# Moving the PSUM evictions of the q products, and of k and v of batch 1, to one unit later in an attention stage

### Which function is being tuned?

```python
x = x + xattn(layernorm(x), ctx, ctx, ctx)            # gelu(x ctx^T) * (x ctx^T) @ ctx
xn = layer_norm(layernorm(x), norm_w, norm_b)
q = xn @ Wq                                           # (2, 512, 512): 8 heads of 64
k, v = split(xn @ Wkv)                                # one head of 64, shared
sim = einsum('bhid,bjd->bhij', q * 64 ** -0.5, k)
out = einsum('bhij,bjd->bhid', softmax(sim), v)
x = x + layer_norm(merge_heads(out) @ Wo, out_norm_w, out_norm_b)
x = x + moe(layernorm(x))                             # 8 experts, top 2
```

### What was edited?

On ScalarE the two halves of each q eviction move from the units u and u+1 to u+1 and u+2, where u is the unit of the product; on VectorE from u+1 and u+2 to u+2 and u+3. The evictions of k and v of batch 1 move from unit 35 to 36 on both engines, and the transposes of v from TensorE's unit 37 to 38. The products stay where they are, and so does the wait of the first transpose of normalised rows (L1389, called in unit 22 of batch 0) for the last q eviction.

```diff
@@ ScalarE, unit u
                     for r in range(2):
-                        for p in q_at(u - r):
+                        for p in q_at(u - 1 - r):
                             q_hi(b, p, (r,))
...
-                    if b == 0 and u == KV_AT:
+                    if b == 0 and u == KV_AT + 1:
                         k_hi(1)
@@ VectorE, unit u
                     for r in range(2):
-                        for p in q_at(u - 1 - r):
+                        for p in q_at(u - 2 - r):
                             q_lo(b, p, (r,))
...
-                    if b == 0 and u == KV_AT:
+                    if b == 0 and u == KV_AT + 1:
                         k_lo(1)
@@ TensorE, unit u
                     if b == 0 and u == KV_AT:
                         k_and_v(1)
-                    if b == 0 and u == KV_AT + 2:
+                    if b == 0 and u == KV_AT + 3:
                         v_turn(1)
```

### What did one profiled run look like?

The page is one execution under the profiler, slowest core; times in us unless marked ns, Lnnn a source line. Parts: engine busy times, 40 slices in busy tenths (PEclk is TensorE's granted clock), DMA queues, the critical chain, the costliest instruction groups (busy, mean ns, idle before and its releaser), DMA issues.

```text
span 1351.9 us, 18180 instructions
## 1 busy us (share of the span) xinstructions
PE 1315.1 (97%) x6075; PEld 1083.0 (80%) x6075; DVE 870.2 (64%) x1174; ACT 682.5 (50%) x943; POOL 398.8 (30%) x338
## 2 busy tenths in 40 slices
PE   6999999999999999999999898999999999999997
PEld 5888888888888888888886676787888888888886
DVE  5644444444485444444445857877999999999994
ACT  3333333333344333333335757752878877877874
POOL 2222222222255222222223626727322222112211
PEclk9999999999999999999999999998999999999999
DMA  7223222222222222222210000323435841466300
GB/s 257 94 104 106 101 93 93 93 93 93 94 94 94 94 102 106 101 93 93 93 63 0 1 1 0 133 87 133 133 100 189 304 150 27 150 217 216 91 9 1
DMA packets 51065, 138.39 MB, mean 102 GB/s; under 512 B 5440, under 2 KB 5952, under 8 KB 51008
## 3 DMA queue, kind: packets, MB, share of 16 engines
q1 hardware_dynamic: 45776, 127.17, 26.1%
q0 software_dynamic: 5232, 10.50, 3.8%
HBM read 223.63 MB, written 10.22 MB: 173 GB/s over the span
## 4 chain that ended last, share of the span: by engine, by line
PE 91%; DVE 5%; ACT 2%; issue 1%; DMA 0%; POOLq 0%; SPq 0%; ACTq 0%
PE bank L1381 28%; PE bank L1383 28%; PE bank L1382 28%; PE bank L1389 4%; DVE activated L1155 1%; DVE probT_lo L1162 1%; PE bank L1541 1%; PE bank L1613 1%; ACT prob L806 1%; PE bank L1542 1%; DVE q_o L1099 0%; ACT probT_hi L800 0%; DVE gu_lo L1082 0%; DMA x_res<-in_x 0%; PE bank L1643 0%
## 5 line engine op out<-in xcount | busy, mean ns | idle before, releaser
L475 POOL TENSOR_TENSOR ctxN_lo<-ctxN_raw,ctxN_hi 128x512 fp32r<-128x512 f32 x128 | 165.3, 1291 | 505.3 <-DVE ctxN_hi L984 505.3
L990 DVE TENSOR_TENSOR hid<-bank,activated 128x512 f32<-128x512 f32 x128 | 88.4, 691 | 277.8 <-ACT activated L683 277.8
L683 ACT ACTIVATE activated<-bank 128x512 f32<-128x512 f32 x128 | 76.6, 598 | 361.3 <-PE bank L1383 361.3
L1381 PE MATMUL bank<-xT_hi,ctxT_lo 128*128 128x512 f32 x512 | 200.5, 392 | 2.1 <-DVE ctxT_lo L977 2.1
L1382 PE MATMUL bank<-xT_lo,ctxT_hi 128*128 128x512 f32 x512 | 199.8, 390 | 0.0
L1383 PE MATMUL bank<-xT_hi,ctxT_hi 128*128 128x512 f32 x512 | 199.7, 390 | 0.0
L1381 PE MATMUL bank<-ctxN_hi,hidT_lo 128*128 128x512 f32 x512 | 199.4, 389 | 0.1
L1383 PE MATMUL bank<-ctxN_hi,hidT_hi 128*128 128x512 f32 x512 | 199.2, 389 | 0.0
L1382 PE MATMUL bank<-ctxN_lo,hidT_hi 128*128 128x512 f32 x512 | 199.2, 389 | 0.0
L1082 DVE TENSOR_TENSOR gu_lo<-raw,gu_hi 128x2048 fp32r<-128x2048 f32 x69 | 156.4, 2292 | 10.1 <-ACT gu_hi L743 4.9
L1381 PE MATMUL bank<-gu_hi,xT_lo 128*128 128x512 f32 x376 | 149.0, 396 | 1.3 <-issue 0.5
(11 more groups left out here) (237 smaller groups left out, 2408.6 us busy)
## 6 DMA issues: line engine op xcount, KB each, us to landing
raw<-in_gate_up SPq DMA_DIRECT2D x69, 1024.0 KB
ctxT_raw<-in_ctx_turned SPq DMA_DIRECT2D x64, 512.0 KB, 3.7
ctxN_raw<-in_ctx_rows SPq DMA_DIRECT2D x64, 512.0 KB, 4.6
wo_raw<-in_gate_up SPq DMA_DIRECT2D x23, 1024.0 KB
xn<-in_down SPq DMA_DIRECT2D x23, 1024.0 KB
x_res<-in_down SPq DMA_DIRECT2D x23, 1024.0 KB
out_x<-x_res SPq DMA_DIRECT2D x8, 256.0 KB, 2.5
xn_rows<-xn SPq DMA_DIRECT2D x8, 256.0 KB, 2.3
```

The lines of the kernel that those rows point to most:

```text
L475: nc.gpsimd.tensor_tensor(ctxN_lo[:, k % 2, :], ctxN_raw[:, (k // 2) % 2, k % 2, :], f32(ctxN_hi[:, k % 2, :]), ALU.subtract).then_inc(ctx ...
L683: nc.scalar.activation(activated[:, k % 2, :], X1[k % 2][:, :], ACT.Gelu_apprx_tanh).then_inc(gelu_done, 1)
L990: V.tensor_tensor(hid[:, k % 2, :], X1[k % 2][:, :], activated[:, k % 2, :], ALU.mult).then_inc(hid_done, 1)
L1381: nc.tensor.matmul(out_ap, l_lo, r_hi, start=start and i == 0, stop=False)
```

### How fast was the old version?

| | |
|---|---|
| median of three executions | 1352.54 us (1350.85 to 1353.61) |
| profiled execution | 1353.64 us, span 1351.9 us, mean granted clock 0.995 |
| attention stage | 722.8 us (first scores) to about 890 us (last eviction of a head output) |
| busy share of the span | PE 97%, DVE 64%, ACT 50%, POOL 30% |
| evictions of q | ACT 16, median 592 ns; DVE 16, median 689 ns |

### What was predicted before the run?

It took no attention-stage engine as full for long: TensorE, VectorE or ScalarE leads by unit, so only waits count. Losses 0.7 + 0.3 + 1.7 - 0.3 = 2.4 us, plus 0.3 for the clock, gave 1355.2 us, range 1353.0 to 1357.6.

### What happened to the run time?

The kernel needs nearly the same time, 0.27% more.

The changed kernel took 1356.57 us (median of ten, 1353.64 to 1357.91) beside 1353.47 us for the kernel before (median of ten, 1350.49 to 1354.07): ratio 1.0027, 95% interval 1.0018 to 1.0035, so 3.1 us slower. The profiled execution took 1355.39 us, its span 1353.6 us, mean granted clock 0.994. The whole program varies by 3 to 5 us between executions of one kernel, so the places of the loss are better read inside the attention stage. Its first score product starts at 722.84 us before and at 721.16 us after, though nothing ahead of it was changed.

The account below looks back on a forecast made before the run.

Parts of the forecast that it names:

- three outcomes: Whole kernel's time: faster by over 0.2% (chance 0.10), within 0.2% (0.43), slower by over 0.2% (0.47).
- sixteen moved evictions: Attention stage: the change adds and removes no work, only moves sixteen short evictions; only waits opened or closed count.
- Pair 1 of batch 0: Attention stage: both engines' evictions leave ScalarE's 3.30 us hole, return two units later; one VectorE eviction, 0.7 us, lost.
- The wait for bank 7: Unit 22, batch 0: transposes wait for pair 3's last q_lo some 2.7 us instead of 1.0; 1.7 us stays.
- A longer pause: TensorE: a longer pause lowers the clock for a few matmuls, 0.3 us lost as an estimate.
- The late evictions of k and v: Before the head product at 800.25: it fills the 0.60 us hole but awaits probT_lo, so only 0.3 us gained.
- Batch 1 loses 0.3 us: Batch 1, pair 1: the start is like batch 0's but less idle, 0.3 us lost; no transposes wait at pair 3.
- the main term: Pair 3 of batch 0: TensorE's wait for bank 7 before unit 22's transposes grows, 1.7 us lost.
- the two pairs: Batch 0, pairs 1 and 3: 0.7 us lost by a VectorE eviction, 1.7 us by the bank 7 wait.
- The strongest objection: Attention stage: ScalarE reaches exponentials earlier, TensorE's 14.9 us waits shrink beyond bank 7's growth; 1351 us, no separate chance.

### Why was the prediction right, and where its sum was off?

It forecast 1355.2 us, 2.7 us above before, with 1353.0 to 1357.6 as the range; the kernel took 1356.57 us against 1353.47 us, 3.1 us more (ratio 1.0027, interval 1.0018 to 1.0035). Of its three outcomes it held "slower by over 0.2%" for the likeliest (0.47), and that one came.

**The main cause is TensorE's wait in unit 22 of batch 0.** The transposes of the normalised rows write bank 7, which holds the q product of pair 3 until VectorE's last eviction of it. That eviction now stands one unit later, behind the remainder of a block (`probT_lo`) that TensorE transposes only in unit 22 itself, so TensorE sits idle until both are written: 2.63 us instead of 1.02. In both traces of the changed kernel the matmuls behind this wait then ran at the lower clock, which cost another 1.58 us. With the evictions of this one pair put back and all others late, the wait was 1.03 us and the time 1351.94 us against 1352.74 (ratio 0.9994, 0.9983 to 1.0006): nothing of the loss was left in the time. With only VectorE's two evictions of this pair late and everything else as before, the wait was 2.93 us and the time 1355.56 us against 1352.40 (1.0026, 1.0015 to 1.0037).

The prediction counted sixteen moved evictions; there are 24 of q, twelve on each engine, besides those of k and v. Nothing in its sum hangs on the count. Term by term, from the starts of the score products in the two traces:

- *Pair 1 of batch 0 leaves a hole of ScalarE unused and returns two units later, where VectorE has no gap: 0.7 us.* Near: 0.57 us by unit 10, and already 0.56 us at VectorE's row maximum of unit 7, ahead of the evictions of pair 2. But they return one unit later, and the hole that stays open is VectorE's: it now idles 0.48 us before its first `probT_lo`. No run moved this pair by itself.
- *The wait for bank 7 grows by 1.7 us, and TensorE sets the pace behind it.* Right: 1.61 us, which is one unit of TensorE's pace there. How the wait of 2.7 us was added up is only in part what the trace shows: it put ScalarE's own half of q at 0.6 us ahead of the chain, where 0.31 us stood behind the transposes, and it left out that VectorE still had a row maximum and a reciprocal to do (0.25 us); the two errors cancel. With ScalarE's halves left where they were and only VectorE's late, the wait was not shorter but longer, 2.93 us. With both engines' evictions of pair 3 late and nothing else, every later score product of the stage was 1.60 us late.
- *A longer pause costs 0.3 us through the clock.* Mis-sized, the largest error of the sum. Where the granted clock fell, it was 0.50 to 0.51 for some 3.3 us, 512 columns took 0.43 us and not 0.23, and 1.58 us were lost. It fell in three of four traces with a pause of 2.6 to 2.9 us, in none of three with one of 1.0 us, and not when ten spare matmuls filled the pause (0.33 us idle). The trace for the estimate was at hand: in the kernel before, the same spacing of 0.43 us stands in unit 2 of batch 0.
- *The late evictions of k and v gain 0.3 us.* Wrong in its sign: 0.32 us lost. The gain that it counted is there: the head product starts 0.05 us behind the last `probT_lo` and not 0.34 us. But it put the transposes of v at nothing in their new place. Between two head products they take 0.72 us from product to product start where 0.23 us is usual, and the product behind them needs 0.34 us and not 0.23 us until the next one starts: 0.6 us in all. No run moved these by themselves; the same 0.33 us stood in the trace with pair 3 of batch 0 put back.
- *Batch 1 loses 0.3 us.* Wrong in its sign: between its first and last score product 0.60 us were gained, and 0.55 with pair 3 of batch 0 put back; the two kernels that leave batch 1 as it was gained nothing (0.01 us at most). In the changed kernel's trace 0.5 us of it comes between units 5 and 7. Which of its three pairs gains was not tried.

These terms give 0.57 + 1.61 + 1.58 + 0.32 - 0.60 = 3.48 us, beside 3.44 us measured from the first to the last score product and 3.1 us in the medians. So the mechanism of the main term was right, but that the whole forecast of 2.7 us came so near is in part luck: it had 1.3 us too little for the clock and 0.6 us too little for k and v, and against that 0.9 us too much for batch 1 and 0.2 us too much for the two pairs.

The strongest objection, that evictions moved away let ScalarE reach the exponentials earlier and give TensorE back more than the wait takes, didn't come true. Those waits fell from 14.9 to 13.9 us for the weight loads; the matmuls' own idle time for exponentials did fall by 2.1 us (10.5 to 8.4), more than the wait for bank 7 grew, but score products that never waited for a q eviction now do so for 1.8 us. It is not the evictions beside other work in units 20 and 21 that cost either: with the transposes also one unit later, the wait was 1.02 us again. That kernel was still 1.0014 of before (1.0004 to 1.0024), for its last remainder of the rows then came 0.89 us late for the product of k.

TensorE's clock has two levels in these rows, 1.2 and 2.4 GHz. The Trainium skill, "TensorE: Matmul & The Clock Gate", Part 1, gives start-to-start times of 426.7 and 215.7 ns for 512 columns at the two; the traces have 0.43 us at the lower and 0.23 us at the upper, so the first agrees and the second is somewhat longer here.

What stays open is how often the clock falls, and why. With both engines' evictions of pair 3 late and nothing else the clock stayed up in the trace, and the time rose by only 0.9 us (1.0008, 0.9998 to 1.0018), less than the 1.60 us of its wait, though the interval holds both. The timed executions weren't traced one by one, but each has a mean granted clock, of the whole program. It was below 0.995 in none of 45 executions of the kernel before, in 11 of 16 of the changed kernel, in four of nine with VectorE's two evictions alone late (these four took 1357.1 us in the mean, the other five 1354.3), in one of ten with this pair put back and all others late, in three of ten with the pause filled, and in only one of ten with both engines' evictions of pair 3 late and nothing else. So the small loss of this last kernel fits a clock that seldom fell there. But its pause is the changed kernel's, 2.64 and 2.63 us, so the length of the pause alone doesn't explain the difference, and the other moves may make the fall likelier. With the transposes one unit later, where the wait was 1.02 us, the mean clock was still below 0.995 in six of ten; where it fell in those isn't known.

### What carries over to other kernels?

Before moving an eviction one pipeline unit later, look for who takes over its PSUM bank, and in which order the engine that evicts will then stand: if it stands there behind an eviction of what TensorE makes in the very unit in which it then waits for the bank, TensorE waits for the whole round trip through the evicting engines. Here one unit less of distance cost just one unit of TensorE's time, 1.6 us. By the code, one unit more would have made the kernel wait for ever, since VectorE's unit 22 needs transposes that TensorE makes in unit 23, behind its wait (not tried). And price a pause of TensorE in two parts, the wait itself, and the slower matmuls that may follow; here the second, where it came, was as large as the first (1.58 and 1.61 us).

### What did the hardware show that was not expected?

The same pause gave different clocks: 2.64 us idle was followed by the full clock in one kernel's trace, 2.63 and 2.64 us by 0.51 in two of another. At the start of the attention stage, with the same instructions up to there, the clock fell in unit 2 in six of eight traces, 1.60 us each time (unit 3 at 7.91 us behind the first score product or at 6.31). That part of the 3 to 5 us by which one kernel's executions differ is of this kind is likely: of 31 executions of the kernel before, the ten with a mean granted clock of 0.997 or more took 1350.6 us in the mean, and the 21 others 1353.3 us. Behind the pauses in unit 22 the clock did not fall at once: in the changed kernel's trace the pause ends at 772.01, and the spacing of the matmuls begins to grow at 773.2 us. And adding ten matmuls (2.56 us of work) to an idle TensorE left the stage 1.5 us shorter than without them: 154.02 and 155.51 us to the last score product.
